# A graph network's mixture-of-experts kernel: four result buffers, router bias once a layer, another order of the opening work

## Chip, cores, metric

The kernel runs on one core of a Trainium2 chip. The metric is the time of one execution in microseconds of device time. The trace is one profiled execution of the kernel before.

## What is computed

`x` is 3125 nodes by 128, float32; `src` and `dst` are 103,125 edges, sorted by `dst`. With E the edges and 8 experts (4 weak, 4 strong), 3 layers, H = 256:

```
h = relu(layernorm(x)) @ W_in + b_in
for l in range(3):
    agg    = segment_sum(h[src], dst) / max(deg, 1)
    logits = concat([h, agg]) @ router_W[l] + router_b[l]
    vals, idx = top_k(logits, 2);  gates = softmax(vals)
    weak   = relu(agg @ weak_W[l] + weak_b[l])
    strong = relu(agg @ W1[l] + b1[l]) @ W2[l] + b2[l]
    h = h + sigmoid(h @ conf_W[l] + conf_b[l]) * sum(gates * chosen experts)
out = x + h @ W_out + b_out
```

## The kernel before

Every engine has its own program, and semaphores written by hand order them. The nodes lie in 25 blocks of 128 rows; the last has 53 rows (`LROWS`). The program has four parts.

**Opening.** x is fetched in one transfer and a short one for the last block. VectorE (DVE) takes mean and variance of all blocks (L527, L530), then searches for the first edge of each window of 16 destinations: it compares the last `dst` of 125 stretches with thresholds, TensorE (PE) sums, GpSimd (POOL) gathers two of the stretches a window by index (L373), and DVE counts in them (L554 to L561). The SyncE queue (SP) turns the result into a row of start addresses by way of HBM and fetches edges from them, one half by SP (L291), the other by POOL (L430). DVE normalises the blocks (L548). Then the first projection runs block by block over PE, ScalarE (ACT) and DVE: PE turns x (L670), ACT takes relu (L468), PE projects (L678), DVE adds the bias and splits the state into a rounded part and its remainder (L568, L122, L124), PE turns the state (L142) and makes the router's share of h (L149) with a further product for the router bias (L152), and ACT keeps both (L130, L135). All of it uses two PSUM banks in turn for each step. POOL meanwhile fills constants, one of them the large `near` (L407), in one row of instructions.

**Adjacency build.** For each of 25 blocks of destinations PE multiplies one-hot tiles (L701): DVE makes one side from keys (L600), ACT the other from distances to `near` (L715, L495). The keys of a body of 16 windows are taken from its edges by DVE (`keys`, L577 to L593) and POOL (`src_keys`), turned by PE (L708), and come into play only when the projection is over. The first body's four one-hot tiles are filled ahead, and then DVE goes on as windows finish.

**Layers.** Each of three layers has a phase A (mean over neighbours, L1683, choice of two experts, and scatter of each block's rows to slots in HBM by POOL, L1267), a phase B (the experts, in units of 256 rows; 29 units a layer, of which 14, 19 and 16 are weak), and, in the first two, a phase C (gather two results for each node, add, turn the state, router products). The last block is scattered with `rows=53`.

In phase B, SP fetches a unit's rows two and more units ahead (L1207); ACT stages them (L1381), and rounds the turned rows (L1374, `upper`); DVE takes the remainder (L1567, `lower`). PE turns (L1710) and multiplies (weak L1724; strong L1734 and L1752). DVE adds the bias of the expert into `y_sb` (L1572, `result`) and scales by the gate in `gated` (L1585, L1587); POOL scatters `y_sb` to `token_results` by index, two halves a unit (L1286). `y_sb` has two buffers, and `sent` holds DVE:

```
def sent(U):
    hold(dve, y_out[0], 32 * (before[3] + U // 2) + 16)
    hold(dve, y_out[1], 32 * (before[3] + (U + 1) // 2) + 16)
```

POOL's loop runs over pairs of units, so with 29 units one further unit is scattered. SP issues the load of the next layer's adjacency (`load_first`, L1158) at the end of phase B, and waits for all results. In phase C four buffers go round: SP fetches the first result (L948), POOL adds the second by an accumulating DMA (L957), DVE adds the state (L972).

**End.** A last block of the program adds the third layer's results and projects to the output (L1871, L1844).

Of the kernel before, what the change touches and what calls it, by code (L numbers as in the profile page):

```python
# [25 lines left out]
F32 = mybir.dt.float32  # L26
# [9 lines left out]
P = 128  # L36
# [3 lines left out]
def gnn_program(nc, x, edges, dst, w_in, b_in, route_w, route_b, pieces, weak_b, b1, b2, w_out, b_out, out):  # L40
# [38 lines left out]
    with ExitStack() as ctx:  # L79
# [12 lines left out]
        route_b_sb = sb("route_b_sb", [1, LAYERS, NE1], F32)  # L92
# [3 lines left out]
        ones_row = sb("ones_row", [1, P], F32)  # L96
# [29 lines left out]
        def keep_transpose(act, n, u):  # L126

            act.wait_ge(hT_done, n + 3)
            hold(act, hl_done, n + 1)
            nc.scalar.activation(hT[:, u].rearrange("p k n -> p (k n)"), bank[6 + u][:, 0:H], ACT.Copy  # L130
                                 ).then_inc(hT_ready, 1)
# [6 lines left out]
        def transpose_block(pe, n, u):  # L138
            pe.wait_ge(new_ready, n + 1)
            pe.wait_ge(hT_ready, n + 1)  # L140
            for k in range(KH):
                last = nc.tensor.transpose(bank[6 + u][:, k * P:(k + 1) * P], h_new[:, u, k * P:(k + 1) * P], identf[:])  # L142
            last.then_inc(hT_done, 1)

        def logits_of_block(pe, n, u, layer):
            pe.wait_ge(hT_ready, n + 3)
            hold(pe, hl_kept, n + 1)
            for k in range(KH):
                nc.tensor.matmul(bank[4 + u][:, 0:NE1], hT[:, u, k, :],  # L149
                                 route_sb[:, bass.ds(layer, 1), k, :].rearrange("p o e -> p (o e)"),  # L150
                                 start=(k == 0), stop=False)
            nc.tensor.matmul(bank[4 + u][:, 0:NE1], ones_row[:],  # L152
                             route_b_sb[:, bass.ds(layer, 1)].rearrange("p o e -> p (o e)"), start=False, stop=True
                             ).then_inc(hl_done, 1)
# [4 lines left out]
        with ExitStack() as c1:  # L159
# [64 lines left out]
            x_in = sem("x_in")  # L224
# [40 lines left out]
            def _(sp):  # L265
                sp.dma_start(x_all[:, 0:NB - 1], x[0:(NB - 1) * P, :].rearrange("(b p) f -> p b f", p=P)).then_inc(x_in, 16)
                sp.wait_ge(s_zero, 1)
                sp.dma_start(x_all[0:LROWS, NB - 1], x[(NB - 1) * P:N, :]).then_inc(x_in, 16)
                with nc.allow_non_contiguous_dma(reason="one word a row"):
                    sp.dma_start(last_i[0:ROWS, :], dst.rearrange("(p k) -> p k", p=ROWS)[:, ROWLEN - 1:ROWLEN]  # L270
                                 ).then_inc(s_last, 16)
                sp.dma_start(w_in_sb[:], w_in).then_inc(s_wait, 16)
                sp.dma_start(b_in_sb[:], b_in.rearrange("(o f) -> o f", o=1).to_broadcast([P, H])).then_inc(s_wait, 16)
                sp.dma_start(route_sb[:], route_w.rearrange("l p k e -> p l k e")).then_inc(s_wait, 16)
                sp.dma_start(route_b_sb[:], route_b.rearrange("(o l) e -> o l e", o=1)).then_inc(s_wait, 16)
# [42 lines left out]
                fetch(1, 1, 0, GBODY // 2)  # L318
# [1597 lines left out]
```

## Time and profile before

| | |
|---|---|
| runs of the kernel before | 1678.58, 1679.4, 1682.12 us; median 1679.4 |
| the profiled execution | 1678.59 us, span 1677.0 us, mean granted clock 0.885 |
| PE busy | 1334.7 us (80% of the span) |
| DVE, ACT, POOL busy | 992.1, 869.1, 572.8 us |
| first one-hot product of the adjacency build | 113.2 us after the span's start |
| adjacency build ends, phase A of layer 0 starts | 396.4 and 414.2 us |
| phase A, B and C of layer 0 | 414.2 to 602.7, to 771.2, to 838 us |

A row of the timeline has the start in us from the span's start, the duration in us, the engine, the line in the kernel, the operation, the tiles it writes and reads, and in brackets how long the engine stood idle before and what ended that. An engine's name with a q is its queue of instructions.

### The profile page before, as it was taken

What the parts mean: (1) busy time and instruction counts of PE and PEld (TensorE: products, weight loads), DVE (VectorE), ACT (ScalarE), POOL (GpSimd) and SP (SyncE); (2) the same over time, 40 slices, a digit from 0 to 9 for tenths busy, and PEclk for the clock granted to TensorE, in tenths of its full rate; (3) what the DMA queues carried; (4) which work ended last, traced back from release to release, by engine and by line L of the source; (5) the groups of instructions that cost most, each with busy time, mean ns of one, the idle gap of its engine ahead of it and who ended that gap; (6) DMA issues with size and microseconds to landing.
All of it is one profiled execution on the core that took longest, in us unless ns stands there. A gap on an engine that the chain in (4) does not pass through costs nothing. (4 is left out here: it accounts for less than half of the span.)

```text
span 1677.0 us, 43269 instructions
## 1 busy us (share of the span) xinstructions
PE 1334.7 (80%) x7959; PEld 1053.6 (63%) x7959; DVE 992.1 (59%) x4120; ACT 869.1 (52%) x1963; POOL 572.8 (34%) x675
## 2 busy tenths in 40 slices
PE   3998898995899935994889994579489998469836
PEld 2854444443677725994767773579477776359824
DVE  6458899993466645563536664556345666456534
ACT  1247777774566613762466761346246675236501
POOL 6324566301132224333312222543322223353322
PEclk9999999997999979996589997999559999699955
DMA  2005766776565424225446652432545553342255
GB/s 66 5 3 149 192 168 171 176 204 181 181 209 198 155 67 126 82 76 130 90 157 206 200 173 61 134 109 85 136 101 193 201 199 128 93 134 76 84 127 110
DMA packets 140458, 223.70 MB, mean 133 GB/s; under 512 B 32585, under 2 KB 107361, under 8 KB 140362
## 3 DMA queue, kind: packets, MB, share of 16 engines
q1 hardware_dynamic: 108378, 167.00, 34.2%
q0 software_dynamic: 31984, 55.64, 12.1%
q8 instruction: 33, 0.54, 0.1%
q14 instruction: 63, 0.52, 0.1%
HBM read 130.47 MB, written 94.08 MB: 134 GB/s over the span
## 5 line engine op out<-in xcount | busy, mean ns | idle before, releaser
L1683 PE MATMUL bank<-h_parts,shared 128*128 128x512 f32 x1875 | 485.7, 407 | 27.4 <-ACT shared L1311 27.4
L1683 PEld LDWEIGHTS bank<-h_parts,shared 128*128 128x128 f32 x1875 | 341.6, 191 | 91.3 <-issue 27.6
L1286 POOL DMA_INDIRECT token_results<-stage,dest x180 | 180.4, 1002 | 307.2 <-DVE stage L1587 143.4
L1267 POOL DMA_INDIRECT slot_inputs<-phase_buffer,slot_now x150 | 150.5, 1003 | 383.4 <-DVEq L1511 275.1
L1311 ACT ACTIVATE shared<-at_in_sb 128x640 fp32r<-128x640 f16 x375 | 242.6, 725 | 3.3 <-issue 1.6
L600 DVE TENSOR_SCALAR oh_m<-iota_m,key_m 128x400 f16<-128x400 f16 x980 | 234.9, 318 | 8.3 <-PE bank L701 6.5
L701 PE MATMUL bank<-oh_m,oh_s 128*128 128x400 f16 x980 | 199.7, 335 | 19.6 <-DVE oh_m L600 8.8
L1710 PE MATMUL bank<-identf,hT 128*128 128x128 f32 x360 | 69.3, 296 | 122.7 <-ACT hT L1381 67.0
L701 PEld LDWEIGHTS bank<-oh_m,oh_s 128*128 128x128 f16 x980 | 85.5, 97 | 112.4 <-issue 65.4
L495 ACT ACTIVATE oh_s<-bank 128x512 f16<-128x512 f32 x250 | 143.2, 597 | 2.6 <-PE bank L715 2.3
L142 PE MATMUL bank<-identf,h_new 128*128 128x128 f32 x200 | 66.3, 435 | 95.5 <-DVE h_new L972 84.9
L482 ACT ACTIVATE piece<-bank 128x400 f16<-128x400 f32 x196 | 99.2, 506 | 64.9 <-PE bank L701 51.3
L1572 DVE TENSOR_TENSOR stage<-bank,bias 128x256 f32 x174 | 71.2, 421 | 100.4 <-PE bank L1724 56.8
L1710 PEld LDWEIGHTS bank<-identf,hT 128*128 128x128 f32 x360 | 42.9, 149 | 133.2 <-issue 133.0
L430 POOL DMA_DIRECT2D ed<-in_edges x96 | 108.2, 1131 | 44.5 <-issue 44.5
L1734 PE MATMUL bank<-shared,w_hi 128*128 128x256 f32 x608 | 112.0, 287 | 6.7 <-DVE shared L1567 6.7
L1325 ACT ACTIVATE phase_buffer<-bank 128x256 f32<-128x256 f32 x75 | 28.9, 385 | 169.8 <-PE bank L1655 169.8
L1374 ACT ACTIVATE shared<-bank 128x256 fp32r<-128x256 f32 x180 | 64.8, 387 | 100.0 <-PE bank L1710 70.2
L1752 PE MATMUL bank<-w_hi,shared 128*128 128x256 f32 x608 | 112.6, 285 | 0.0
L1398 ACT ACTIVATE phase_buffer<-bank,b_sb 128x256 f32<-128x256 f32 x152 | 72.6, 478 | 68.7 <-PE bank L1734 68.0
L142 PEld LDWEIGHTS bank<-identf,h_new 128*128 128x128 f32 x200 | 35.6, 214 | 109.3 <-DVE h_new L972 89.9
L1381 ACT ACTIVATE hT<-phase_buffer 128x512 f32 (+1 forms) x93 | 58.7, 632 | 86.6 <-DMA phase_buffer<-slot_inputs 55.1
(198 smaller groups left out, 2567.9 us busy)
## 6 DMA issues: line engine op xcount, KB each, us to landing
at_in_sb<-at_scratch SPq DMA_DIRECT2D x75, 800.0 KB, 4.6
slot_inputs<-fill SPq DMA_DIRECT2D x24, 1161.0 KB, 9.3
phase_buffer<-slot_inputs SPq DMA_DIRECT2D x96, 258.0 KB, 2.8
at_scratch<-piece SPq DMA_DIRECT2D x25, 800.0 KB, 4.2
stage<-in_pieces SPq DMA_DIRECT2D x60, 256.0 KB
phase_buffer<-token_results SPq DMA_DIRECT2D x48, 128.0 KB, 2.4
phase_buffer<-token_results POOLq DMA_DIRECT2D x48, 128.0 KB, 3.2
y_got<-token_results SPq DMA_DIRECT2D x24, 128.0 KB, 2.4
```

Source lines behind the costliest of these rows:

```text
L142: last = nc.tensor.transpose(bank[6 + u][:, k * P:(k + 1) * P], h_new[:, u, k * P:(k + 1) * P], identf[:])
L430: pool.dma_start(ed[:, par, g * CH:(g + 1) * CH, :], edges[bass.ds(first, CAP), :].rearrange("(p k) two -> p k two", k=CH)).then_inc(ed_in ...
L495: nc.scalar.activation(oh_s[:, half, GRP * g:GRP * (g + 1)].rearrange("p c n -> p (c n)"), bank[6 + g % 2][:], ACT.Relu).then_inc(hot_s_re ...
L600: last = nc.vector.tensor_scalar(oh_m[:, gi % HOTS, c], iota_m[:], key_m[:, par, s:s + 1], None, ALU.is_equal)
L701: last = nc.tensor.matmul(bank[gi % 4][:, 0:MW], oh_s[:, half, gi * CH + c], oh_m[:, gi % HOTS, c], start=(c == 0), stop=(c == CH - 1))
L1267: nc.gpsimd.indirect_dma_start(out=slot_x[:], out_offset=bass.IndirectOffsetOnAxis(ap=slot_now[0:rows, v % 2, k:k + 1], axis=0), in_=agg_o ...
L1286: nc.gpsimd.indirect_dma_start(out=results[:], out_offset=bass.IndirectOffsetOnAxis(ap=dest[:, p, s:s + 1], axis=0), in_=y_sb[:, p, s], in ...
L1311: last = nc.scalar.activation(at_r[:, u].rearrange("p s d -> p (s d)")[:, cols], at[:, cols], ACT.Copy)
L1683: last = nc.tensor.matmul(bank[u][:, 0:2 * H], at_r[:, slot, s, :], h_parts[:, s].rearrange("p k f -> p (k f)"), start=(a + s == 0), stop= ...
L1710: last = nc.tensor.transpose(bank[x_bank[s]][:, k * P:(k + 1) * P], x_now[:, s, k * P:(k + 1) * P], identf[:])
L1734: last = nc.tensor.matmul(bank[unit_bank[f]][:, 0:TOK], w[:, NWEAK + KH * (e - NWEAK) + k, f * P:(f + 1) * P], a[:, k].rearrange("p s n -> ...
L1752: last = nc.tensor.matmul(bank[3 + s][:, 0:H], a[:, f, s * P:(s + 1) * P], w[:, q, cols], start=(f + j == 0), stop=(f == KF - 1 and j == 2))
```

## The change

Opening: the last `dst` words are fetched first, x in four parts with a semaphore each; POOL makes first what the row search needs (`s_early`), then the constants for the turns, then the gathers, then `fill` and the rest; `piece` is cleared by DVE. DVE does the row search's first half ahead of the statistics and its second half ahead of the normalising, which goes on inside the projection loop, three blocks ahead. Transposes of x use bank 0 alone, of the state bank 1 alone, router products bank 4 alone; bank 5 takes the first body's keys, whose work (DVE after block 16, PE and ACT at step 18 and one group of distances at each step after it) is put into the projection loop.

Router bias: the product with a row of ones is gone; DVE adds the bias to all of `h_logits` at each layer's start.

Phase A: the last block is scattered with 128 rows, those past the end to a slot number out of bounds.

Phase B: `y_sb` has four buffers and lies in `at_in_sb`; POOL waits for a unit's transfer to land and passes it on as `y_free`, which DVE waits for at a unit's start (`ring_free`); ACT, not DVE, scales by the gate (`gate`), as the last of its work in a unit. POOL's loop runs over groups of four units, so three units without a destination (`pad`, slot `nowhere`) fill the 29 up to 32. `load_first` moves into phase C, behind the first four fetches and behind a wait for all the groups of four.

```diff
             def _(sp):
-                sp.dma_start(x_all[:, 0:NB - 1], ...).then_inc(x_in, 16)
-                sp.wait_ge(s_zero, 1)
-                sp.dma_start(x_all[0:LROWS, NB - 1], ...).then_inc(x_in, 16)
                     sp.dma_start(last_i[0:ROWS, :], ...).then_inc(s_last, 16)
+                for c, (lo, hi) in enumerate(PARTS):
+                    sp.dma_start(x_all[:, lo:hi], ...).then_inc(x_in[c], 16)
+                sp.wait_ge(s_early, 1)
+                sp.dma_start(x_all[0:LROWS, NB - 1], ...).then_inc(x_in[XC], 16)
...
             def _(dve):
+                nc.vector.memset(piece[:], 0.0)
+                dve.wait_ge(s_early, 1)
...
+                AHEAD = 3
+                for b in range(AHEAD):
+                    normalise(b)
+                dve.wait_ge(s_wait, 64)
+                for b in range(NB):
+                    if b + AHEAD < NB:
+                        normalise(b + AHEAD)
+                    first_state(b)
+                    if b == KEYS_AT - 2:
+                        dve.wait_ge(s_near, 1)
+                        edges_in(0, GBODY // 2, GBODY // 2)
+                        keys(0, 0, SLOTS)
...
             def _(pe):
+                    if b == KEYS_AT:
+                        pe.wait_ge(s_near, 1)
+                        for half in range(2):
+                            turn_keys(half, 0, 3, bank[5][0:3 * BC, half * P:(half + 1) * P])
+                    if KEYS_AT < b <= KEYS_AT + NGRP:
+                        distances(0, b - KEYS_AT - 1, 0)
...
         def logits_of_block(...):
-            nc.tensor.matmul(bank[4 + u][:, 0:NE1], ones_row[:],
-                             route_b_sb[:, bass.ds(layer, 1)]..., start=False, stop=True)
...
@@ SyncE, phase C @@
+                def phase_c(l):
+                    for v in range(GOT):
+                        fetch_block(sp, y_got, l, v, v, P)
+                    every_quad_sent()
+                    load_first(l + 1)
...
@@ GpSimd, phase A @@
-                    scatter(NB - 1, 0, LROWS)
+                    scatter(0, 0)
                     with pool.Fori(0, (NB - 1) // AGG) as i:
+                        for k in range(AGG):
+                            scatter(AGG * i + 1 + k, (1 + k) % AGG)
...
@@ GpSimd, phase B @@
+                    def landed(q, quads_so_far):
+                        hold(pool, y_out[q], 32 * quads_so_far + 16)
+                        pool.sem_inc(y_free, 1)
+                    with pool.Fori(0, quads) as i:
+                        for q in range(YRING):
+                            U = YRING * i + q
+                            landed((q + 2) % YRING, quads_before + i + q // 2)
                             for s in range(2):
+                                hold(pool, y_final, 2 * (units + 3 * l + U) + s + 9)
...
@@ ScalarE, phase B @@
+                    def gate(e, G, U, s):
+                        hold(act, y_ready, 2 * G + s + 3)
+                        ...
+                        nc.scalar.activation(y, y, ACT.Relu if e < NWEAK else ACT.Copy, scale=scale).then_inc(y_final, 1)
...
@@ VectorE, phase B @@
+                    def pad(U):
+                        for k in range(YRING - 1):
+                            ring_free(U + k)
+                            nc.vector.tensor_copy(dest_of(U + k), nowhere[:])
+                        dve.drain().then_inc(pad_ready, 1)
```

## Rows read from the trace of the kernel before

**Rows 1.** Weak units, layer 0: length; busy PE, PEld, DVE, ACT, POOL; clock, DMA share, GB/s.

```profile
614.50:669.60 55.10, 33.52 (x224) 29.75 (x222) 30.07 (x97) 18.34 (x42) 25.55 (x26) 0.90 0.39 115
```

**Rows 2.** Timeline of the opening, DVE and POOL.

```profile
2.21 5.42 POOL L349 MEMSET piece<- 128x6400 f16 x1
...
10.37 4.93 DVE L527 BATCH_NORM_STATS2 stats<-x_all 128x6 f32<-128x128 f32 x25 [10.37 <-DMA x_all<-in_x]
...
15.38 1.76 DVE L530 BATCH_NORM_AGGREGATE mv<-stats 128x2 f32<-128x6 f32 x25
...
19.33 0.17 DVE L542 TENSOR_SCALAR row_idx<-full_rows 128x2 uint32<-128x2 f32 x1
...
26.71 0.58 DVE L554 CAST rows_f<-rows_i 128x825 f32<-128x825 int32 x1
...
30.77 0.17 DVE L561 TENSOR_SCALAR start_i<-start_f 128x2 int32<-128x2 f32 x1
...
37.53 8.74 POOL L407 TENSOR_TENSOR near<-own,coef 128x5120 f16<-128x5120 f32 x1
...
39.44 6.99 DVE L122 CAST h_parts<-h_new 128x256 fp32r<-128x256 f32 x1
```

**Rows 3.** Timeline of PE inside the first projection.

```profile
42.76 0.59 PE L152 MATMUL bank<-route_b_sb,ones_row 1*128 1x9 f32 x2
43.28 0.47 PE L670 MATMUL bank<-identf,x_all 128*128 128x128 f32 x1
```

**Rows 4.** PE by line, 20.6 to 103.8 us: busy, mean ns | idle before, releaser.

```profile
L142 PE MATMUL bank<-identf,h_new 128*128 128x128 f32 x50 | 16.0, 425 | 10.4 <-DVE h_new L568 10.4
```

**Rows 5.** Timeline from the first keys to the build.

```profile
100.21 0.19 DVE L577 TENSOR_SCALAR src_hi<-ed 128x80 int32<-128x80 int32 x1
...
105.37 0.65 PE L708 MATMUL bank<-identf,key_k 128*120 128x128 f32 x2 [1.55 <-POOLq L424]
...
115.11 1.38 DVE L600 TENSOR_SCALAR oh_m<-iota_m,key_m 128x400 f16<-128x400 f16 x5 [5.94 <-PE bank L701]
```

**Rows 6.** Timeline, end of phase A in layer 0.

```profile
599.24 1.61 POOL L1267 DMA_INDIRECT slot_inputs<-phase_buffer,slot_now  x1 [3.12 <-issue]
...
607.84 51.40 SPq L1207 DMA_DIRECT2D phase_buffer<-slot_inputs  x15
```

**Rows 7.** Scatters issued in 581 to 593 us, then 593 to 608: median us to landing.

```profile
slot_inputs<-phase_buffer,slot_now POOLq DMA_INDIRECT x4, 2.8
...
slot_inputs<-phase_buffer,slot_now POOLq DMA_INDIRECT x4, 4.1
```

**Rows 8.** Timeline of a weak unit in layer 1.

```profile
1077.49 0.41 PE L1710 MATMUL bank<-identf,hT 128*128 128x128 f32 x2 [1.34 <-ACT hT L1381]
...
1079.04 0.39 ACT L1374 ACTIVATE shared<-bank 128x256 fp32r<-128x256 f32 x1 [1.69 <-PE bank L1710]
1079.96 0.63 ACT L1381 ACTIVATE hT<-phase_buffer 128x512 f32 x1 [0.53 <-issue]
...
1083.93 0.42 DVE L1572 TENSOR_TENSOR stage<-bank,bias 128x256 f32 x1 [1.10 <-DMA token_results<-stage,dest]
```

**Rows 9.** Timeline of a strong unit in layer 1.

```profile
1136.46 0.43 DVE L1599 TENSOR_TENSOR shared<-phase_buffer,shared 128x256 fp32r<-128x256 f32 x1 [0.31 <-ACT shared L1399]
...
1137.24 0.40 PE L1752 MATMUL bank<-w_hi,shared 128*128 128x256 f32 x2
...
1138.32 0.81 DVE L1572 TENSOR_TENSOR stage<-bank,bias 128x256 f32 x2 [0.63 <-DMA token_results<-stage,dest]
...
1139.29 0.48 ACT L1398 ACTIVATE phase_buffer<-bank,b_sb 128x256 f32<-128x256 f32 x1 [1.60 <-PE bank L1734]
```

**Rows 10.** Timeline of POOL from phase B into phase C, layer 0.

```profile
770.25 0.98 POOL L1286 DMA_INDIRECT token_results<-stage,dest  x1 [0.30 <-issue]
776.66 3.70 POOL L957 DMA_DIRECT2D phase_buffer<-token_results  x4 [5.43 <-DMA phase_buffer<-token_results]
```

**Rows 11.** DMA issues on the page: count, KB each, median us to landing.

```profile
at_in_sb<-at_scratch SPq DMA_DIRECT2D x75, 800.0 KB, 4.6
```

More of the change, by code:

```diff
@@ L484, in evacuate, with keep_keys @@
                                          ACT.Copy).then_inc(win_evac, 1)
-                def keep_keys(k, half):
-                    hold(act, kT_done, k + 1)
-                    nc.scalar.activation(keyT[0:3 * BC, half], bank[4 + half][0:3 * BC, P:2 * P], ACT.Copy
+                def keep_keys(k, half, place=None, count=0):
+                    hold(act, kT_done, count or k + 1)
+                    nc.scalar.activation(keyT[0:3 * BC, half], bank[4 + half][0:3 * BC, P:2 * P] if place is None else place, ACT.Copy
                                          ).then_inc(kT_ready, 1)
@@ L1078, in gnn_program @@
             y_final = sem("y_final")
-            y_out = [sem("y_out0"), sem("y_out1")]
+            y_free = sem("y_free")
+            pad_ready = sem("pad_ready")
+            y_out = [sem(f"y_out{q}") for q in range(YRING)]
             x_bank = (0, 7)
@@ L1259, in phase_a, with scatter @@
                     nc.gpsimd.dma_start(b1_sb[:], b1[bass.ds(l, 1)].rearrange("o p u -> p (o u)")).then_inc(small_in, 16)
-                    def scatter(b, v, rows=P):
+                    def scatter(b, v):
                         n = NB * l + b
@@ L1391, in unit @@
                                     stage_rows(X + 2, U + 2)
+                            for s in range(2):
+                                gate(e, G, U, s)
                             return
@@ L1403, in unit @@
                         stage_rows(X + 2, U + 2)
+                        for s in range(2):
+                            gate(e, G, U, s)
+                    def pad(U):
+                        hold(act, pad_ready, l + 1)
+                        act.sem_inc(y_final, 6)
                     before = before_layer(act)
@@ L1411, in phase_b @@
                     stage_rows(before[0] + l + 1, 1)
-                    each_expert(act, unit, before, counts)
+                    each_expert(act, unit, before, counts, pad)
                 def phase_c(l):
@@ L1509, in place @@
                         hold(dve, agg_free, n + AGG - 1)
-                        nc.vector.tensor_copy(slot_now[:, u], slot_f[:])
+                        if last:
+                            nc.vector.memset(slot_now[:, u], XROWS)
+                            dve.drain()
+                        R = slice(0, LROWS if last else P)
+                        nc.vector.tensor_copy(slot_now[R, u], slot_f[R])
                         dve.drain().then_inc(slot_ready, 1)
@@ L1614, in phase_b @@
                         lower(before[0] + l, s)
-                    each_expert(dve, unit, before, counts, sent)
-                    dve.drain()
-                    dve.sem_inc(y_final, 2)
+                    each_expert(dve, unit, before, counts, pad)
                 def phase_c(l):
```

289 lines of the change are left out of this document (150 added, 139 removed).

## Prediction

> **What bounds the kernel now.** I read the page first, then the chain that ended last, which covers only the end of the program; so each stretch has to be read by itself, with busy times by stretch, the waits, and the timeline of the places that the diff touches.
>
> The opening is paced by PE's loop of the first projection, from 20.6 to 103.8 us. For 25 blocks that is 83.2 us, of which PE stood idle 10.4 us for DVE's new state [rows 4]. The idle time has two places: DVE's normalising and row search, up to 30.94 us, and DVE's cast, which lasts 6.99 us because it lies inside POOL's `near` of 8.74 us [rows 2]. Only then come keys and one-hots; DVE's own pace of the adjacency build starts at 115.11 us [rows 5], and from there it is nearly always busy. What starts that line earlier is gained in full.
>
> At the end of phase A everything waits for the scatter of the last block: POOL starts it at 599.24, and SP fetches the first rows at 607.84 [rows 6].
>
> In the weak units nobody is busy: PE 33.5 of 55.1 us for 14 units, 3.94 us each [rows 1]. DVE waits for PE or, as the row shows, for a scatter of `y_sb` to land [rows 8]. In strong units PE is full and ACT waits 1.60 us for it in each [rows 9]. Phase C goes round a ring of transfers.
>
> **Opening.** DVE clears `piece` itself. POOL's memset of it took 5.42 us [rows 2]; DVE has no such row. By the rows its 400-column form of one-hots or the 825-element cast at 0.58 us would give 3.8 to 4.5 us, its 1.07 us pass over 825 elements 8.3 us; I take POOL's 5.4. The row search's first half takes 2.2 us after it, so it ends at 7.9 us instead of 19.5 [rows 2]. Statistics of 25 blocks are 4.93 us and no longer wait for all of x, which was in at 10.37 us: 12.9 us. Aggregation 1.8 and the second half of the row search (26.71 to 30.94, 4.2 us) bring it to 19 us, with ACT's root hidden behind it, and a first normalised block lets PE start at 20 us, about as before [rows 2]. The gain is that PE isn't stopped by the normalising and the row search, the greater part of those 10.4 us.
>
> The Trainium skill ("VectorE: DVE Perf Modes", section "Zero memsets can be issued as uint32 (trn2)") has a memset take one cycle per element whatever its type, which speaks against the move: 6400 elements would be an estimated 6.7 us on VectorE. By that the opening would end 1.3 us later. No row here shows it.
>
> PE's loop: (83.2 - 10.4) / 25 = 2.91 us a block [rows 4]. Without the bias product, the step loses 43.28 - 42.76 = 0.52 us [rows 3], so 25 x 2.39 = 59.8 us. The single banks add waits only for things that ACT finished a step earlier: nothing. DVE's block rises by a normalise of 0.26 us to some 1.7 us, under 2.39: hidden; if not, PE would lose 0.2 us a block.
>
> Three things are added. `near` still stops DVE's casts, now also the normalising, at about 29 to 38 us; PE has some 3.5 us of work in hand, so it loses 5 us (bounds 2.7 and 8.7). The keys: from DVE's first key operation to PE's turn it is 5.2 us [rows 5]. DVE begins after block 16, which ends in the middle of PE's steps 17 and 18; PE waits about 3.4 us (0 to 6) and behind it, in PE's and ACT's queues, everything of the projection. POOL has finished its own edge fetches by then; a late one would add to this wait. Distances: ten products of 512 columns, 0.35 us each by 0.40 us for two of 256 [rows 9]: 3.5 us.
>
> PE's loop so ends at 20 + 59.8 + 5 + 3.4 + 3.5 = 92 us. Then nothing of the old 11.3 us lies between, save that DVE has to fill four tiles and take the second body's keys: 20 operations at 1.38 / 5 = 0.28 us and some 1.5 us, 7 us together [rows 5], begun about 4 us before PE's end. The build's line starts at 95 instead of 115.1 us: **-20 us** (-11 to -25).
>
> **Scatter of the last block.** Its two transfers took 1.61 us each to issue and 4.1 us in the median of four to land where whole blocks took 2.8 [rows 6, 7]. The second starts 1.61 + 0.30 us after the first, at 601.15, and SP's fetch comes 6.7 us after that. With 128 rows: 599.24 + 0.98 + 0.30 for the first, 2.8 to land and 0.4 for SP makes 603.7, 4.1 us earlier. DVE's plan of the units goes on meanwhile and ends before that. Other layers look alike, 4.3 us on average: **-13 us** (0 to -16).
>
> The Trainium skill ("DMA: Bandwidth & Descriptors", section "Why a DMA increments its semaphore by 16 and not by 1") lets the number of DMA engines be a divisor of the row count, so one engine for 53 rows and 16 for 128. By that the move restores the 2.8 us; what rows out of bounds cost isn't shown by any row here.
>
> **Weak units.** With four buffers DVE no longer waits for landings. What is next, step by step: ACT's staging starts 0.92 us after its first `upper` (1079.04 to 1079.96) and takes 0.63; PE follows 0.15 later; turns and the first half's six products take 1.25 us from 1077.49; ACT answers 0.30 later [rows 8]. That is 3.25 us a unit. POOL's two stores need 2 x (0.98 + 0.30) = 2.6 us [rows 10], below it. ACT's queue: 0.92 + 0.53 + two gates of 0.4 (a copy of this size takes 0.39 [rows 8]) + 0.65 for the loop = 2.9, below it too, and the gates lie where ACT was idle 1.69 us. A unit takes 3.94 us now with the stage's two ends [rows 1], for which I take 3.83 in between, so 46 intervals of 49 gain 0.58: **-27 us** (0, if POOL or ACT keep 3.83, to -42, if only ACT's queue counts).
>
> **Strong units.** Here the gates lie on the way. ACT starts a unit's first activation at 1139.29; DVE's results end at 1139.13 [rows 9]. The second gate must follow them (0.30), and the activation that gate (0.45): 1139.9, 0.6 later. The slack is small: the remainder of the fourth part ends at 1136.89 and PE takes it at 1137.24 [rows 9], 0.35 less 0.15 for the signal. So PE loses 0.4 us in 35 of 38 units: **+14 us** (0 to +25).
>
> **Ends of phase B.** The padding is three units where it was one: two more of 2.6 us. In layer 0 it was done at 771.24 and added first at 776.66, when the fetch was in [rows 10]. Fetches now start earlier, but POOL gets there at about 778.4: +1.8 us. Then the loads of the adjacency, two of 800 KB at 4.6 us [rows 11], stand in SP's queue ahead of fetches 5 to 8: about +3 us. Two layers: **+10 us** (+2 to +16). They were hidden behind strong units before. After the last layer SP waits for all padding: **+5 us** (+2 to +6). The bias product gone from phase C gives 0.5 us a layer: **-1 us**. DVE's three additions of the bias cost 0.3 us each: within rounding.
>
> **Sum.** -20 - 13 - 27 + 14 + 10 + 5 - 1 = -32 us. The profiled execution took 1678.6, so 1646.6; it lies 0.8 us under the median of the runs, 1679.4. I give 1647 us.
>
> **Rivals.**
> 1. *The gates cost PE nothing in strong units* (signals faster than 0.75 us together). For: ACT waits 1.60 us there. Against: most of that is before DVE's results exist. 1647 - 14 = 1633 us.
> 2. *The wait only moves*: POOL, which now waits for landings itself before it issues, paces the weak units as before. For: the signal to a store was slow. Against: two units may be in flight. 1647 + 27 = 1674 us.
> 3. *The opening gives 8 us*: PE's wait for the keys and for `near` are each some 6 us longer, DVE being two jobs behind. 1659 us.
> 4. *Skipped rows land as late as the 53 rows did.* 1660 us.
> 5. *Slower*: ScalarE's queue becomes the bound of all units. Each gate waits for DVE in program order, ahead of the next unit's first `upper` or activation; if that puts 0.7 us more into each of the 81 intervals than I allow, +57: 1704 us. It decides from 0.4 us a unit. For: only 0.35 us between 2.9 and 3.25, and PE is full in strong units. Against: 1.6 us idle in both kinds.
>
> **Chances.** Forecast 0.45 (own range 1637 to 1658), rivals 0.14, 0.12, 0.10, 0.08 and 0.08, something else or no change 0.03. To leave out no more than 2 in 10 the range takes in the forecast, the first, third and fourth, and the unknown sizes: 1626 to 1670. Faster by over 0.2% (about what a measurement of this kernel can tell from none) is all but the fifth and the rest: 0.89; within 0.2%, 0.03; slower 0.08.
>
> **What would show it.** Right: DVE's one-hots run without a break from 95 us; no product for the router bias; a stop of PE of about 5 us inside `near` and one of 3 us ahead of the keys' turn; SP's first fetch of rows some 3.5 us after the last scatter; weak units at 3.2 to 3.3 us, strong at 6.4, with PE idle before L1752; POOL's first addition of phase C later. Wrong: weak units still at 3.8 with POOL waiting for landings; strong ones at 6.05; the last scatter landing after more than 4 us; PE waiting at the first keys for more than 6 us; and a stretch that I have not priced, the load in phase C above all.

## The result and the profile after

The changed kernel takes 1618.4 us (median of 4 runs, 1617.6 to 1628.7), the kernel before 1679.0 us beside it: a ratio of 0.965, 95% interval 0.961 to 0.969, so 60.6 us are gained where 32 were forecast. The time lies below the range of 1626 to 1670 us. The profiled execution took 1617.6 us with a span of 1616.0.

The table holds what each term of the sum became. Its measured column is read from the two traces, as the distance between the same two instructions in each. Weak units run from their first product to the first one of the strong units, strong units from there to their last product.

| term | predicted, us | measured, us |
|---|---|---|
| opening, to the first window product (113.24, now 79.89) | -20 | -33.4 |
| adjacency build | 0 | -1.0 |
| phase A, three layers | 0 | +0.9 |
| end of phase A to first weak product, three layers | -13 | -15.3 |
| weak units | -27 | -25.8 |
| strong units | +14 | +10.2 |
| strong end to POOL's first addition, two layers | +4 | -2.1 |
| phase C: adjacency loads | +6 | +5.0 |
| phase C: bias product gone | -1 | -4.2 |
| end of the last layer | +5 | +4.7 |
| sum | -32 | -61 |

**The opening.** First the timeline of DVE in the kernel after, which answers to [rows 2]:

```profile
1.90 2.73 DVE L532 MEMSET piece<- 128x3200 uint32 x1 [1.90 <-PEq L1986]
...
6.43 0.17 DVE L541 TENSOR_SCALAR row_idx<-full_rows 128x2 uint32<-128x2 f32 x1
...
15.26 4.08 DVE L554 CAST rows_f<-rows_i 128x825 f32<-128x825 int32 x1
...
30.24 8.88 DVE L123 TENSOR_TENSOR h_parts<-h_new,h_parts 128x256 fp32r<-128x256 f32 x1
```

The clearing of `piece` took 2.73 us where 5.4 were taken. It went out as 3200 words of 4 bytes, half the elements. The Trainium skill ("VectorE: DVE Perf Modes", section "Zero memsets can be issued as uint32 (trn2)") describes this form, with one cycle for each word, an estimated 3.3 us by its figures. The trace agrees in the form; its 2.73 us is less, and it is the trace that counts. What was won there is lost at 15.26: the same cast of 825 elements took 0.58 us in [rows 2] and takes 4.08 here, beside this row of POOL, whose list of group numbers runs until 18.90:

```profile
15.06 3.84 POOL L346 IOTA gidx<- 128x980 f32 x1
...
30.10 8.74 POOL L412 TENSOR_TENSOR near<-own,coef 128x5120 f16<-128x5120 f32 x1
```

So PE's loop starts at 22.15 us, not at 20. The second row is `near`, and the 8.88 us of DVE above lie over it. PE's own timeline shows the stop, a step of the loop after it, and two steps some 9 us later:

```profile
39.77 0.69 PE L140 MATMUL bank<-identf,h_new 128*128 128x128 f32 x2 [8.52 <-DVE h_new L574]
...
40.97 0.45 PE L686 MATMUL bank<-identf,x_all 128*128 128x128 f32 x1
41.22 1.06 PE L694 MATMUL bank<-w_in_sb,h 128*128 128x256 f32 x2
...
43.21 0.45 PE L686 MATMUL bank<-identf,x_all 128*128 128x128 f32 x1
...
50.90 0.31 PE L686 MATMUL bank<-identf,x_all 128*128 128x128 f32 x1
51.05 0.60 PE L694 MATMUL bank<-w_in_sb,h 128*128 128x256 f32 x2
...
52.06 0.30 PE L686 MATMUL bank<-identf,x_all 128*128 128x128 f32 x1
```

The same instructions take 1.06 us for the pair of projections at 41 us and 0.60 at 51; a step goes from 43.21 - 40.97 = 2.24 us to 52.06 - 50.90 = 1.16 (1.36 in the mean of the short ones). These are TensorE's two clock levels, 1.2 and 2.4 GHz, as the granted clock of the stretches says: 0.50 with the long durations, 1.00 with the short ones (columns: stretch, its length, busy PE, PEld, DVE, ACT, POOL, clock, DMA share, GB/s). After:

```profile
39.00:49.00 10.00, 9.23 (x37) 8.09 (x38) 7.19 (x22) 3.36 (x12) 4.09 (x8) 0.50 0.12 9
49.00:60.00 11.00, 10.42 (x72) 7.86 (x71) 9.45 (x29) 5.49 (x24) 4.76 (x9) 1.00 0.12 9
60.00:69.00 9.00, 3.95 (x19) 3.40 (x20) 5.42 (x22) 1.68 (x7) 2.56 (x10) 0.65 0.05 4
69.00:80.00 11.00, 10.48 (x74) 8.57 (x73) 9.23 (x31) 9.76 (x30) 3.62 (x7) 0.98 0.09 7
```

Before, the same loop:

```profile
55.00:100.00 45.00, 45.00 (x174) 39.62 (x174) 18.12 (x48) 13.17 (x47) 5.45 (x10) 1.00 0.04 3
```

```profile
55.09 1.06 PE L678 MATMUL bank<-w_in_sb,h 128*128 128x256 f32 x2
```

The other rows of the opening: PE's stop for the keys, and the first window product.

```profile
65.84 0.66 PE L711 MATMUL bank<-identf,key_k 128*120 128x128 f32 x2 [4.84 <-issue]
...
79.89 0.67 PE L704 MATMUL bank<-oh_m,oh_s 128*128 128x400 f16 x3 [0.26 <-issue]
```

At the high level PE outruns DVE. From 50.3 to 57.9 us DVE's timeline marks no gap, and from one addition to the next it is 1.48 us, which becomes PE's step too, after two steps of 1.16 just behind the rise:

```profile
53.47 0.42 DVE L574 TENSOR_TENSOR h_new<-bank,b_in_sb 128x256 f32<-128x256 f32 x1
...
54.95 0.42 DVE L574 TENSOR_TENSOR h_new<-bank,b_in_sb 128x256 f32<-128x256 f32 x1
```

**End of phase A**, layer 0, answering to [rows 6]; the timeline of POOL and SP's queue:

```profile
565.44 0.98 POOL L1316 DMA_INDIRECT slot_inputs<-phase_buffer,slot_now  x1 [2.89 <-issue]
...
566.72 1.10 POOL L1316 DMA_INDIRECT slot_inputs<-phase_buffer,slot_now  x1 [0.30 <-issue]
...
569.67 5.13 SPq L1243 DMA_DIRECT2D phase_buffer<-slot_inputs  x4
```

From scatter to fetch it is 4.23 us; it was 8.60, and 4.4 was predicted.

**A weak unit** in layer 1, answering to [rows 8]. ACT's two gates of 0.45 us follow its second rounding. DVE's addition of the bias has 0.18 us of idle time ahead of it and no wait for a landing, where it had 1.10; from the first product at 1016.87 to that of the next unit at 1020.06 it is 3.19 us:

```profile
1016.38 0.37 ACT L1433 ACTIVATE shared<-bank 128x256 fp32r<-128x256 f32 x1
1016.62 0.41 PE L1786 MATMUL bank<-identf,hT 128*128 128x128 f32 x2 [0.99 <-ACT hT L1440]
1016.65 0.90 ACT L1448 ACTIVATE at_in_sb<-at_in_sb,phase_buffer  x2
...
1018.11 0.42 DVE L1654 TENSOR_TENSOR at_in_sb<-bank,bias 128x256 f32 x1 [0.18 <-issue]
```

**A strong unit** in layer 1, answering to [rows 9]. ACT's gates end at 1086.90 and the unit's first activation starts there; the unit's first products are at 1085.31, so it is 1.56 us behind them, where it was 0.99. DVE copies the row numbers (L1667) ahead of its first remainder, with 0.55 us of idle time before the copy:

```profile
1085.78 1.12 ACT L1448 ACTIVATE at_in_sb<-at_in_sb,phase_buffer  x2 [0.94 <-DVE at_in_sb L1654]
...
1086.70 0.17 DVE L1667 CAST dest<-phase_buffer  x1 [0.55 <-issue]
...
1086.87 0.48 ACT L1466 ACTIVATE phase_buffer<-bank,b_sb 128x256 f32<-128x256 f32 x1
```

**Into phase C**, layer 0, answering to [rows 10], POOL:

```profile
732.84 0.98 POOL L1343 DMA_INDIRECT token_results<-at_in_sb,dest  x1 [0.41 <-issue]
734.71 3.70 POOL L975 DMA_DIRECT2D phase_buffer<-token_results  x4 [0.89 <-issue]
745.99 0.89 POOL L975 DMA_DIRECT2D phase_buffer<-token_results  x1 [7.57 <-DMA phase_buffer<-token_results]
```

Seven stores in a row end with the row at 732.84, 1.3 us each, none of them waiting for a landing: one real half and three units of padding. Then the fifth addition waits 7.57 us for a fetch that stands behind the adjacency loads in SP's queue:

```profile
735.29 0.93 SPq L1187 DMA_DIRECT2D at_in_sb<-at_scratch  x2
741.37 3.39 SPq L966 DMA_DIRECT2D phase_buffer<-token_results  x2
```

### The profile page after: what moved, and what is told of

It is laid out like the page before. It is cut to its first block and busy times, and to the rows that moved or that the text cites. A ratio compares the mean times of both kernels' runs of the same rounds, so it can differ in the third digit from the quotient of the medians.

```text
span 1616.0 us, 43438 instructions
## 1 busy us (share of the span) xinstructions
PE 1273.5 (79%) x7809; PEld 993.3 (61%) x7809; DVE 961.2 (59%) x3966; ACT 942.8 (58%) x2137; POOL 581.6 (36%) x685
## 5 line engine op out<-in xcount | busy, mean ns | idle before, releaser
L1343 POOL DMA_INDIRECT token_results<-at_in_sb,dest x192 | 187.6, 977 | 285.4 <-ACT at_in_sb L1448 251.5
L1316 POOL DMA_INDIRECT slot_inputs<-phase_buffer,slot_now x150 | 147.2, 981 | 382.0 <-DVEq L1592 259.6
L140 PE MATMUL bank<-identf,h_new 128*128 128x128 f32 x200 | 62.2, 411 | 121.7 <-DVE h_new L990 112.3
L435 POOL DMA_DIRECT2D ed<-in_edges x96 | 115.5, 1208 | 39.5 <-issue 39.5
L1828 PE MATMUL bank<-w_hi,shared 128*128 128x256 f32 x608 | 117.8, 292 | 2.6 <-DVE shared L1672 0.2
L1810 PE MATMUL bank<-shared,w_hi 128*128 128x256 f32 x608 | 109.4, 283 | 6.7 <-DVE shared L1649 6.7
L1672 DVE TENSOR_TENSOR shared<-phase_buffer,shared 128x256 fp32r<-128x256 f32 x152 | 64.7, 426 | 74.5 <-ACT shared L1467 74.5
L1448 ACT ACTIVATE at_in_sb<-at_in_sb,phase_buffer x174 | 82.7, 503 | 39.8 <-DVE at_in_sb L1654 36.0
L1649 DVE TENSOR_TENSOR shared<-bank,shared 128x256 fp32r<-128x256 f32 x180 | 72.9, 423 | 54.2 <-ACT shared L1433 49.4
```

The costliest lines, as they stand in the source:

```text
L435: pool.dma_start(ed[:, par, g * CH:(g + 1) * CH, :], edges[bass.ds(first, CAP), :].rearrange("(p k) two -> p k two", k=CH)).then_inc(ed_in ...
L1316: nc.gpsimd.indirect_dma_start(out=slot_x[:], out_offset=bass.IndirectOffsetOnAxis(ap=slot_now[:, v % 2, k:k + 1], axis=0), in_=agg_out[:, ...
L1343: nc.gpsimd.indirect_dma_start(out=results[:], out_offset=bass.IndirectOffsetOnAxis(ap=dest[:, q, s:s + 1], axis=0), in_=y_sb[:, q, s], in ...
L1810: last = nc.tensor.matmul(bank[unit_bank[f]][:, 0:TOK], w[:, NWEAK + KH * (e - NWEAK) + k, f * P:(f + 1) * P], a[:, k].rearrange("p s n -> ...
L1828: last = nc.tensor.matmul(bank[3 + s][:, 0:H], a[:, f, s * P:(s + 1) * P], w[:, q, cols], start=(f + j == 0), stop=(f == KF - 1 and j == 2))
```

## Experiments

The first five are about why the opening gave 33 us. Names that begin with b are the kernel before with one edit, those with a the kernel after. Each was timed against the kernel before; medians of before were 1679 to 1682 us.

### The bias product taken out of before

```diff
-            nc.tensor.matmul(bank[4 + u][:, 0:NE1], ones_row[:],
-                             route_b_sb[...], start=False, stop=True).then_inc(hl_done, 1)
+            last.then_inc(hl_done, 1)
...
+                    nc.vector.tensor_tensor(h_logits[:], h_logits[:],
+                                            route_b_sb[:, bass.ds(l, 1)].to_broadcast([P, NB, NE1]), ALU.add)
```

> The kernel before with one part of the change alone: no product for the router's bias in any block, the bias added once a layer by DVE. Theory A (clock): the projection loop, which ran at the 1.2 GHz durations for 83 us although PE had no gap, rises to the 2.4 GHz durations once that product is gone. A step at the low level is 2.24 us, at the high one some 1.35 to 1.45; the 20 steps after `near` (from 47 us on) go from 2.86 to 1.45 us: -28 us, about 1651 us, and the granted clock is 1.00 with short products from about 50 us. Theory B (only the product itself): the step loses 0.62 us at the low level, 20 steps: -12 us, about 1667 us, all products still at the long durations.

Measured: 1646.0 us, ratio 0.982 (0.977 to 0.988), -33 us by the medians; the first window product at 87.47 us, 25.8 earlier. PE's steps, in the timeline of this kernel:

```profile
67.03 0.31 PE L667 MATMUL bank<-identf,x_all 128*128 128x128 f32 x1
67.18 0.60 PE L675 MATMUL bank<-w_in_sb,h 128*128 128x256 f32 x2
...
68.25 0.31 PE L667 MATMUL bank<-identf,x_all 128*128 128x128 f32 x1
```

A step is 1.22 us. It was 2.86. This part of the change, which the forecast priced at 13 us in the opening, gives 26 there by itself, with the old order of work. Theory A holds, and B is out. The time alone would not have told the size so well, as the four runs spread from 1642.0 to 1660.1 us.

### The bias product put back into after

The reverse of the same edit, in the kernel after.

> The kernel after with only the router's bias product put back in each block (one row, as before) and the addition once a layer taken out. Theory A (clock): the projection loop stays at the 1.2 GHz durations from 22 us to its end; 17 steps that ran at 1.3 to 1.45 us take 2.86, the other 8 gain 0.6 less what the stop for `near` hides: +26 to +30 us, about 1646 us. Theory B (the clock rose for the new order, the stops or the keys' products): steps cost 0.3 us more at the high level, +8 us, about 1626 us.

Measured: 1648.5 us, ratio 0.983 (0.981 to 0.985), +30 us against after; first window product at 102.13, 22.2 us later. By stretch:

```profile
50.00:80.00 30.00, 28.32 (x109) 24.73 (x110) 14.72 (x49) 8.90 (x33) 7.95 (x20) 0.50 0.06 5
```

Here the trace holds an earlier change of the clock (the loop's first steps ran at the high level, and PE stopped for `near`), so the column can be read: 0.50 from 40 to 100 us, with PE busy 10.00 of 10 us in most of it, steps of 2.86 us and turns of x at 0.47, as in the kernel before.

The level was up here once with the product in place: the turns of x took 0.30 to 0.33 us from 23.75 us to the stop, with the first bias product at 25.32. So what the runs show is that the level did not come back in a loop with this product, not that the product brings it down.

The four openings also give the price of the new order of work alone: 11.1 us with the bias product in both (113.24 to 102.13), 7.6 with it in neither (87.47 to 79.89).

### What in that product does it

Three forms of it in the kernel before: one of 128 rows (each 1/128, against the bias on all partitions) and 9 columns; one of one row and 128 columns, ahead of the logit products; and one of 128 rows and 128 columns.

```diff
-        ones_row = sb("ones_row", [1, P], F32)
+        ones_row = sb("ones_row", [P, P], F32)
-        route_b_sb = sb("route_b_sb", [1, LAYERS, NE1], F32)
+        route_b_sb = sb("route_b_sb", [P, LAYERS, P], F32)
...
+            nc.tensor.matmul(bank[4 + u][:, 0:P], ones_row[:], route_b_sb[...], start=True, stop=False)
```

> The kernel before, the bias product kept but over 128 rows of 1/128 against the bias on all partitions, where it was one row: same result, same number of products and columns. Theory A1 (it is the one row: a product that uses 1 of 128 rows of the array keeps the clock down): the loop rises to the 2.4 GHz durations, step some 1.7 us instead of 2.86 in 20 steps, -20 to -24 us, about 1657 us. Theory A2 (it is the share of time or the kind of instruction, not its rows): no change, 1679 us.

> The kernel before, the bias product kept with its one row, but over 128 columns, 119 of them zeros that nobody reads, and ahead of the block's two logit products: more work for PE in each step than before. Theory C (columns): what kept the clock down in the projection loop is that products of 9 columns fill PE's time with few columns passing, so with 128 columns it rises; the 20 steps after `near` go from 2.86 to some 1.4 to 1.6 us, -20 to -27 us, about 1656 us, although the product costs more. Theory D (a further product in the step keeps it down, whatever its size): the loop stays at the 1.2 GHz durations and its step grows by 0.1 to 0.4 us, 0 to +8 us, about 1683 us.

> The kernel before, its bias product now over 128 rows and 128 columns at once (each alone left the loop at the 1.2 GHz durations), ahead of the two logit products. Theory E (work of the array, rows by columns): a product that is large in both lifts the clock; 20 steps of 2.86 go to about 1.5 us, -20 us or more, about 1655 us. Theory D (a further product per step of any size keeps the loop down): steps of some 3.1 to 3.3 us as with 128 columns alone, 1690 to 1700 us.

Measured, with the stretch from 50 to 80 us of each, in this order:

```profile
50.00:80.00 30.00, 30.00 (x127) 26.84 (x125) 13.18 (x35) 9.44 (x34) 7.63 (x14) 1.00 0.08 6
```

128 rows, 9 columns: 1674.5 us, ratio 0.998 (0.997 to 0.999). Steps of 2.66 us, turns of x at 0.45 us to the end of the loop.

```profile
50.00:80.00 30.00, 30.00 (x103) 22.16 (x101) 10.38 (x28) 7.60 (x28) 7.62 (x14) 1.00 0.08 6
```

One row, 128 columns: 1699.7 us, ratio 1.010 (1.007 to 1.013). Steps of 3.26 us, all at the low level. Theory C is out. The step is 0.40 us longer, at the end of what D allowed, but the time rose by 19 and not by at most 8 us: 10 in the opening, 3 to 4 in each of the two phases C, where this product is made too.

```profile
50.00:80.00 30.00, 30.00 (x201) 27.50 (x199) 20.41 (x54) 13.60 (x53) 7.62 (x14) 0.82 0.08 6
```

128 rows and 128 columns: 1660.4 us, ratio 0.988 (0.986 to 0.990). Steps of 2.66 us until 59.5 us, turns of x at 0.31 us and steps of 1.4 from 61.5 us on. The first and the third have the same steps of 2.66 us, the same number of products and an equally busy PE at the low level, and only the third rises. So neither a busy PE nor the count of products decides. What the chip goes by is not settled beyond this. Five kernels with a product that is narrow in one direction (before and the one with the last scatter, 128 rows, 128 columns, and after with the product put back) stayed low from the stop for `near` to the end of the loop, 45 to 60 us. Of those without one that have this stop, seven of eight rose again 5 to 19 us after it, and the eighth (all gates on DVE, below, whose opening is that of after) not within 24 us. The two timed runs of the third form are 1660.35 and 1660.47 us, and the ten of the first 1672.4 to 1679.2, so it is not one lucky trace.

The Trainium skill ("TensorE: Matmul & The Clock Gate", Part 1) has the chip set this clock by how busy TensorE was shortly before. The falls agree with that: after the stop of 8.52 us the granted clock was 0.50. The rows above do not bear it out where PE was busy 30.00 of 30.00 us and stayed at 1.2 GHz, and there the rows decide.

### The keys behind the projection

In the kernel after, `KEYS_AT` is 26 and not 18.

> The kernel after with the keys' turns and the distances behind the projection (the step of the keys 26 instead of 18), all else as in after. Theory 1 (the prediction's): keys inside hide DVE's keys, POOL's squares and ten distances; behind the loop they come back as some 8 to 10 us, less the stop of 4.8 us and the low clock after it: +3 to +5 us, about 1622 us. Rival: the stop for the keys inside costs PE its clock too (0.66 granted in 60:70), so both cost the same: 0, 1618 us.

Measured: 1624.3 us, ratio 0.969 (0.964 to 0.974), +6 us by the medians, though the four runs go from 1618.6 to 1636.5 and the two intervals overlap; first window product at 87.03, 7.1 later. In this run the level rose only at 58 us, against 49 in after: four more steps at 2.24 us, some 3.5 of the 7 us by an estimate from these steps. That the keys inside are worth their stop of 4.84 us is likely by the rest, and not shown.

### `near` in slices, and `near` on ACT

```diff
-                nc.gpsimd.tensor_tensor(near[:], own[:]..., coef[:]..., ALU.mult)
+                for c in range(8):
+                    nc.gpsimd.tensor_tensor(near[:, C], own[:, C]..., coef[:]..., ALU.mult)
```

> The kernel after with POOL's `near` written in 8 slices of 5 columns of `own` where it was one operation of 8.7 us. Theory 1 (the stop is the length of one POOL instruction, and costs the clock too): DVE gets in between slices, so PE's stop of 8.5 us nearly goes and the granted clock doesn't fall after it (4 steps at 2.24 instead of 1.45 us, 3 us more): -6 to -11 us, about 1609 us. Rival (DVE is held out as long in sum, a slice at a time, or the wait for the keys grows by what is gained): 0 to -2 us, 1617 us.

Measured: 1619.5 us, ratio 0.962 (0.959 to 0.965), 1 us from after. The theory fell. The timeline of POOL and DVE shows why:

```profile
35.81 5.12 POOL L414 TENSOR_TENSOR near<-own,coef 128x640 f16<-128x640 f32 x4
35.85 0.41 DVE L576 TENSOR_TENSOR h_new<-bank,b_in_sb 128x256 f32<-128x256 f32 x1
...
36.35 0.86 DVE L121 CAST h_parts<-h_new 128x256 fp32r<-128x256 f32 x1
37.28 1.32 DVE L123 TENSOR_TENSOR h_parts<-h_new,h_parts 128x256 fp32r<-128x256 f32 x1
38.53 1.27 DVE L570 TENSOR_SCALAR x_all<-x_all,mv,rstd 128x128 f32<-128x128 f32 x1
```

Three of DVE's four operations of a block take 0.86 to 1.32 us where they take 0.3 to 0.43 alone: they end with the slices of some 1.28 us, one after the other. The addition that reads a PSUM bank (L576) isn't held. The Trainium skill ("SBUF — State Buffer", "SBUF: two separate sides") tells this as a lock on a shared pair of ports that is held for a whole instruction. The rows agree. With shorter instructions each wait was shorter, and there were more of them.

```diff
+                    if NEAR_AT <= b < NEAR_AT + 8:
+                        for c in range((b - NEAR_AT) * BC // 8, (b - NEAR_AT + 1) * BC // 8):
+                            last = nc.scalar.activation(near[:, c], coef[:], ACT.Copy, scale=own[:, c:c + 1])
```

> The kernel after with one edit of the opening alone: `near` made by ACT in 40 activations over blocks 9 to 16, not by POOL in one operation of 8.7 us. Theory 1 (a stop of DVE costs its length on PE and then the low clock): no stop at 31 to 39 us, -8 to -12 us, about 1608 us. Rival (the gain of the version meant to beat after came from the earlier keys and the strong units; ACT's activations cost what the stop did): 0 to -3 us, 1617 us.

Measured: 1611.1 us, ratio 0.958 (0.956 to 0.960), -7 us; first window product at 73.41, 6.5 earlier. The stop is gone. The clock is not what it saves: the level fell all the same at 42.6 us, for five steps of 2.24 us, after three steps of 1.95 to 2.20 us in which PE waited for ACT's relu, which now shares ACT with the slices of `near`:

```profile
40.70 0.30 PE L692 MATMUL bank<-identf,x_all 128*128 128x128 f32 x1 [0.58 <-ACT h L473]
```

So the gain is a little under the stop's length, and the second half of theory 1 fell.

### The last scatter alone

```diff
-                    scatter(NB - 1, 0, LROWS)
+                    scatter(NB - 1, 0)
```

> The kernel before with one part alone: the last block of phase A scattered as 128 rows whose indices past the token count are out of bounds, where it was 53 rows. The prediction's theory (53 rows land 1.3 us late and are followed by SP's fetch): -13 us over three layers, 1666 us. Rival (in after the shorter way from phase A to phase B came from the rest of the change, such as the bias or POOL's loop without a tail): 0 to -4 us, 1677 us.

Measured: 1669.2 us, ratio 0.993 (0.990 to 0.996), -12 us; from the last scatter to the fetch:

```profile
598.35 0.98 POOL L1267 DMA_INDIRECT slot_inputs<-phase_buffer,slot_now  x1 [2.96 <-issue]
...
602.46 5.16 SPq L1207 DMA_DIRECT2D phase_buffer<-slot_inputs  x4
```

4.11 us, against 8.60. The term is right, and it is this part's own.

### Gates and the copy of row numbers

Four kernels from after: the gates of all units on DVE; those of strong units alone; DVE's wait for a free buffer and its copy moved behind the remainders; and both of the latter two. Of the edits below, the first two parts move the strong gates, and the third is the late copy.

```diff
-                        for s in range(2):
-                            gate(e, G, U, s)          # ACT, strong units
+                        if e >= NWEAK:
+                            dve.drain()
+                            for s in range(2):
+                                nc.vector.tensor_scalar(y, y, scale, None, ALU.mult).then_inc(y_final, 1)
...
                             for s in range(2):
                                 lower(X + 1, s)
+                        ring_free(U)
+                        nc.vector.tensor_copy(dest_of(U), x_rows[...])
                         for s in range(2):
                             result(e, G, U, s)
```

> The kernel after with its four result buffers, but the gates of all units on DVE, as before. Theory 1 (the prediction's: ACT's gates lie in PE's way in strong units, +0.35 to 0.6 us each, and the buffers alone gave the weak units their gain): strong units back at 6.05 us, -10 us; weak ones 3.2 to 3.5 us, 0 to +9: about 1613 us. Rival (the strong units are slower for the wait on the ring or the index copy on DVE, not for the gates): strong units stay at 6.4 to 6.6 us, 1618 to 1625 us.

> The kernel after, gates of weak units on ACT, of strong units on DVE. Theory 1: weak units stay at 3.2 to 3.3 us, strong ones go back to 6.05: -10 us, about 1608 us. Rival (not the gates): 1618 us.

> The kernel after, DVE's wait for a free result buffer and its copy of the row numbers moved from the head of the unit to just ahead of the results (in strong units behind the remainders). Gates stay on ACT. Theory F (two ways have grown alike: ACT's gates hold ACT's first activation, and DVE's copy holds its first remainder; either alone keeps strong units at 6.3 to 6.6 us): 0 to -3 us, about 1617 us. Theory G (the copy alone): strong units back at 6.05, -9 us, 1610 us.

> The same, and the gates of strong units on DVE. Theory F: both ways are clear now, strong units at 6.0 to 6.1 us, -9 us against after, about 1610 us. Theory H (neither; the ring of four or POOL's order of stores slows the strong units): 1616 to 1620 us.

Measured; the sums are from the first to the last product of one line (L1800 for weak units, L1810 for strong), over the three layers, and so a little shorter than the terms above:

| kernel | time, us | ratio to before | weak, us | strong, us |
|---|---|---|---|---|
| before | 1679 | 1 | 184.8 | 226.2 |
| after | 1618.4 | 0.965 (0.961 to 0.969) | 159.0 | 235.5 |
| all gates on DVE | 1626.5 | 0.967 (0.964 to 0.970) | 164.7 | 235.7 |
| strong gates on DVE | 1620.6 | 0.964 (0.960 to 0.967) | 159.0 | 232.7 |
| copy late | 1626.5 | 0.969 (0.967 to 0.970) | 158.1 | 240.5 |
| both | 1606.4 | 0.957 (0.956 to 0.959) | 159.2 | 220.2 |

With the gates of strong units on DVE and the copy left where it was, DVE itself is in the way:

```profile
1081.95 0.62 DVE L1686 TENSOR_SCALAR at_in_sb<-at_in_sb,phase_buffer  x2 [0.19 <-issue]
1083.08 0.17 DVE L1665 CAST dest<-phase_buffer  x1 [0.51 <-issue]
1083.33 0.81 DVE L1670 TENSOR_TENSOR shared<-phase_buffer,shared 128x256 fp32r<-128x256 f32 x2
```

From the end of the gates to the first remainder it is 0.76 us, for a copy of 0.17: the wait for a free buffer comes at the head of the unit. With both edits:

```profile
1080.16 0.47 ACT L1466 ACTIVATE phase_buffer<-bank,b_sb 128x256 f32<-128x256 f32 x1 [1.60 <-PE bank L1818]
```

ACT again waits 1.60 us for PE, as in [rows 9], and a unit is down to 6.0 us, from 6.4 in after. Theory F is right in its main point: there were two ways of like length, and either edit alone is worth at most 3 us of 15 in the strong units. It missed that the late copy alone makes strong units 5 us slower. There the copy stands between DVE's remainders and its results, which begin 0.46 us after the last remainder's end instead of 0.18, and ACT's gates wait for them. The time rises by 8 us by the medians (the intervals overlap a little); where the other 3 went wasn't found. With all gates on DVE the 8 us have another source: weak units take 5.7 more, and the level of the opening never rose before the keys, so the first window product came 4.0 us later (83.92). This kernel also splits the gain of the weak units: with DVE's gates kept and the four buffers alone they went from 184.8 to 164.7 us, and the gates on ACT gave the last 5.7.

### A version that beats both

Strong gates on DVE, the late copy, `near` on ACT, and DVE's first keys behind block 13.

> A version meant to beat after: gates of strong units on DVE, the late copy, `near` made by ACT in 40 activations of 128 elements spread over blocks 9 to 16 of the projection, where POOL's one operation stopped DVE for 8.9 us, and DVE's first keys behind block 13 instead of 16. Theory 1 (what stops DVE in the opening also costs PE its clock): opening -10 to -14 us (stop 8.5, four steps at the low level 3, keys 2), strong units -9: about 1598 us. Rival (ACT's 40 activations stand in the way of its relus and of the keys' turn): opening 0 to -4, about 1607 us.

Measured: 1597.8 us (1595.9 to 1603.5), ratio 0.952 (0.949 to 0.954): 20.6 us under after. The first window product comes at 70.47 us, 9.4 earlier, and strong units take 220.0 us, 15.5 less.

## Why the prediction was wrong

The direction was right, and so were the mechanisms of the weak units and of the last scatter. The time fell out of the range for two terms, of 13 us in the opening and 10 at the ends of phase B.

**The step that failed first: "PE's loop: (83.2 - 10.4) / 25 = 2.91 us a block ... so 25 x 2.39 = 59.8 us".** It took the durations of [rows 3] as fixed and only struck out the bias product's 0.52 us. Those were durations at 1.2 GHz, and with the product gone the loop rose to the other level. Steps at the low level were 2.24 us, near enough. But 14 of 25 ran at the high level in 1.36 us: 14 x (2.39 - 1.36) = 14.4 us, against a miss of 13.4. The smaller errors were: start at 22.15, not 20; the stop for `near` 8.52, not 5; the stop for the keys 4.84, not 3.4 (+7 together); 11 low steps 0.15 us shorter (-2), and seven distances that cost nothing, as they lie where DVE has no gap and sets the pace (-2). That is +3 us, so some 2 us of the miss aren't assigned. The new order of work, for which the forecast had 7 us, gave 7.6 to 11.1. The profile before had the sign in it: one turn of x, a product of 128 by 128 in f32, took 0.47 us [rows 3], and two products of the same shape in a weak unit took 0.41 together [rows 8].

**"DVE's block rises ... to some 1.7 us, under 2.39: hidden."** Right for the low level. At the high one it became the bound, at 1.48 us, and 1.22 once there was nothing left to normalise.

**Ends of phase B, "+10".** Two of its three parts failed. *Padding, "+1.8 us"* a layer: it is -1.1. That step looked at POOL's padding alone; but in the kernel before, SP's fetch itself came late, at 773.65, 2.4 us after the padding's last store was issued at 771.24, and the padding's stores began 2.9 us after the last real one (766.05 and 768.97). SP's first fetch came 11.0 us after the last strong product and now comes 6.9 after it, and POOL's stores stand 1.3 us apart. That is read from the traces; no run tests it alone. *The loads, "about +3 us"* a layer: right, the fifth addition comes 11.3 and 11.0 us after the first, where it was 8.6 and 8.7. *The bias product, "-1 us"*: too small. The ring of phase C turns in 2.19 us a block where it took 2.31, 20 times in each of two layers: -4.9, of which -4.2 is left at the phase's end. With the product put back the ring takes 2.34 and 2.27, and from POOL's first addition to its last it is 57.9 and 57.8 us instead of 55.1 and 54.9. So its 0.52 us of PE were in the ring's way in part; the clock was at 0.50 there in both kernels, and no level changed.

**The last scatter, "-13".** Right, with 4.4 us a layer and the part run alone at -12.

**Weak units, "3.25 us", -27.** Right: 3.19, and -25.8, of which the gates on ACT are 5.7 (above). Rival 2, that POOL waits for landings instead, did not come: its stores of the first half start some 1 us after a gate.

**Strong units, "+14".** The size was near (+10.2), the reason half of it. Taking the gates out of ACT's queue alone gave back 2.8 us; DVE's copy at the head of the unit, which the forecast left without a price, is the second way, and the experiment with both edits shows what was to be had: 15.3 us.

**The end, "+5".** Right at 4.7.

Of the rivals, the first was nearest in its time (1633 us), for another reason; 3, 4 and 5 did not come. A strong unit is 0.3 us longer in all, and not 0.7. What was missing among them is a rival for the clock of the opening. A range that took it in would have reached 14 us lower, to 1612, by the estimate above.
